# Last stage of a two-block perceiver rebuilt: one fused norm, rows kept in SBUF, eight MLP groups beside the sending, results weighted and scattered per expert

**Profiler page.** One profiled execution on the slowest core, in us unless ns is written; L12 is line 12 of the kernel. 1 busy time (PEld: TensorE's weight loads), 2 busy tenths in 40 slices (PEclk: granted clock), 3 DMA queues, 4 the chain that ended last, 5 costly groups with the idle time before them and its releaser, 6 DMA issues. The chain is left out here.

```text
span 1256.8 us, 30139 instructions
## 1 busy us (share of the span) xinstructions
PE 925.1 (74%) x11588; PEld 650.3 (52%) x11588; DVE 650.1 (52%) x2091; ACT 484.4 (39%) x846; POOL 316.1 (25%) x317
## 2 busy tenths in 40 slices
PE   5998667774999999995777876787688588108920
PEld 2554446664677777772545554455456366005620
DVE  3444257775566666643666754666765564510012
ACT  2443155542544444432445452544434233103400
POOL 2110043332111111102222210422321454360045
PEclk9889678877999999995899887888888699558965
DMA  6787500003000000002332410000000100013323
GB/s 241 278 284 267 205 3 2 0 2 113 24 1 1 1 0 1 1 1 77 121 110 76 126 36 18 2 2 1 0 2 3 51 0 1 21 46 101 109 69 90
DMA packets 37558, 78.09 MB, mean 62 GB/s; under 512 B 3912, under 2 KB 20936, under 8 KB 36936
## 3 DMA queue, kind: packets, MB, share of 16 engines
q1 hardware_dynamic: 33744, 68.28, 16.0%
q0 software_dynamic: 3712, 8.40, 2.4%
HBM read 68.27 MB, written 8.39 MB: 61 GB/s over the span
## 5 line engine op out<-in xcount | busy, mean ns | idle before, releaser
L193 POOL TENSOR_SCALAR variance<-moments 128x4 f32<-128x4 f32 x64 | 14.7, 230 | 567.7 <-DVE moments L172 567.0
L1095 PEld LDWEIGHTS bank<-ew,f_hidden 128*128 128x128 f32 x1024 | 124.1, 192 | 29.7 <-issue 29.7
L1153 ACT ACTIVATE f_hidden<-bank,small 128x512 f32<-128x512 f32 x128 | 87.4, 688 | 103.9 <-PE bank L1084 102.1
L1095 PE MATMUL bank<-ew,f_hidden 128*128 128x128 f32 x1024 | 124.3, 275 | 0.0
L1084 PE MATMUL bank<-f_zT,ew 128*128 128x512 f32 x256 | 123.7, 607 | 0.0
L1254 DVE SCALAR_TENSOR_TENSOR X<-bank,f_share,X 128x128 f32<-128x128 f32 (+1 forms) x256 | 72.0, 344 | 95.2 <-PE bank L1095 95.2
L184 DVE TENSOR_SCALAR Z<-X,moments,rstd 128x128 f32 (+1 forms) x160 | 82.8, 580 | 30.6 <-POOL rstd L195 30.5
L318 PE MATMUL bank<-KX,QX 128*128 128x128 f32 x512 | 81.9, 308 | 0.7 <-issue 0.5
L417 PE MATMUL bank<-const,Z 128*128 128x128 f32 x128 | 29.8, 377 | 68.0 <-DVE Z L184 67.7
L318 PEld LDWEIGHTS bank<-KX,QX 128*128 128x128 f32 x512 | 69.2, 210 | 16.4 <-issue 15.5
L436 ACT ACTIVATE QX<-qT,const 128x512 f32<-128x512 f32 x96 | 64.4, 715 | 17.0 <-POOL qT L1814 8.6
(11 more groups left out here) (213 smaller groups left out, 1839.5 us busy)
## 6 DMA issues: line engine op xcount, KB each, us to landing
keysT<-ctxT_dram SPq DMA_DIRECT2D x64, 514.0 KB, 6.1
c_keysN<-ctxN_dram SPq DMA_DIRECT2D x32, 512.0 KB, 6.0
f_w<-g_w_dram SPq DMA_DIRECT2D x16, 256.0 KB, 3.6
ew<-f_w_dram SPq DMA_DIRECT2D x2, 1024.0 KB, 11.4
rowspace_dram<-zeros SPq DMA_DIRECT2D x1, 2048.0 KB, 9.7
f_places<-rowspace_dram SPq DMA_DIRECT2D x8, 256.0 KB, 3.2
results_dram<-f_result POOLq DMA_DIRECT2D x8, 256.0 KB, 3.9
out_dram<-X SPq DMA_DIRECT2D x8, 256.0 KB
```

Of the source, the lines that this page charges most:

```text
L1095: mm = nc.tensor.matmul(bank[6 + k][:, t * D:(t + 1) * D], hidden[:, e % 4, f, t * P:(t + 1) * P], ew2[:, at:at + D], start=(f == 0), stop ...
L1153: nc.scalar.activation(hidden[:, e % 4, f, :], bank[2 + 2 * (e % 2) + f][:, :], ACT.Gelu, bias=W("f_b1")[:, 2 * e + f:2 * e + f + 1]).then ...
```

**Old kernel.**

- time, median of 3 runs: 1246.18 us (1244.6 to 1250.9)
- span of the profiled execution: 1256.8 us
- TensorE busy in the span: 925.1 us, 74%
- GpSimd busy in the span: 316.1 us, 25%
- first and last send issued (L2131): 1085.89 and 1126.24 us
- first rows of the experts requested (L2220): 1131.63 us
- first gather issued (L2335): 1207.71 us
- a 256 KB load of rows, issue to landing: 3.2 us

**Reference program.**

```python
x = x + _L1_ffn_ref(_layernorm(x), ...)

def _L1_ffn_ref(x, attn_nw, attn_nb, wg, inter_w, inter_b, output_w, output_b, res_*...):
    residual = x.reshape(S, M)                      # S = 4096, M = 128
    attn_out = layer_norm(residual, attn_nw, attn_nb)           # a second norm, eps 1e-12
    combine, dispatch = top1_gate(attn_out, wg, capacity)       # 8 experts, 512 places each, first come
    dispatched = einsum('sec,sm->ecm', dispatch, attn_out)
    h = gelu(einsum('ecm,emi->eci', dispatched, inter_w) + inter_b[:, None, :])   # 128 -> 512
    expert_out = einsum('eci,eim->ecm', h, output_w) + output_b[:, None, :]       # 512 -> 128
    moe_out = einsum('sec,ecm->sm', combine, expert_out)
    rh = gelu(attn_out @ res_inter_w + res_inter_b)             # a dense MLP of the same size
    res_mlp_out = rh @ res_output_w + res_output_b
    coef = softmax(attn_out @ res_coef)
    return res_mlp_out * coef[:, :1] + moe_out * coef[:, 1:] + residual
```

**Modification.** The stage becomes one block without barriers inside, unrolled. The two norms are fused: both reciprocal deviations come from one set of moments, and X is updated by a scale and a shift on ACT. The normalised rows of all 32 tiles stay in SBUF (Z2), each with two more columns, the token's number and its weight; they are sent without a copy as rows of 520 bytes (gain and bias are applied after the rows come back). The dense MLP of all eight groups is issued after the gate, beside routing and sending, with two buffers for the hidden layer. All expert weights are loaded once at the stage's start. Each expert's results are multiplied by the rows' weight and scattered to the token's row in `results`, which is then read in straight loads. `rowspace` and `results` are cleared in the third stage, with the numbers of spare rows in the added columns.

```diff
 # experts_0, sync: clearing
+sp.dma_start(a["rowspace"][0:E1 * CAP, D:ROW].rearrange("(p r) d -> p r d", p=P),
+             C("blank").rearrange("p (r d) -> p r d", d=2)).then_inc(places_cleared, 16)
+sp.dma_start(a["results"][0:TOKENS, :].rearrange("(p r) d -> p r d", p=P),
+             zeros[:, :].unsqueeze(1).to_broadcast([P, TOKENS // P, D])).then_inc(places_cleared, 16)
 # experts_1, sync
+sp.dma_start(w1[:, :, :], a["g_w1"].rearrange("e p f -> p e f")).then_inc(w1_loaded, 16)
+sp.dma_start(w2[:, :, :, :]...).then_inc(w2_loaded, 16)
...
+for k in range(2):
+    sp.wait_ge(rows_sent[k], 16 * TILES // 2)
+for e in range(E1):
+    sp.dma_start(places[:, e, :, :], rowspace[e * CAP:(e + 1) * CAP, :]...).then_inc(places_loaded[e % 2], 16)
...
+for k in range(2):
+    sp.wait_ge(rows_returned[k], 16 * TPG * E1 // 2)
+for g in range(GROUPS):
+    sp.dma_start(fetched(g)..., results[g * GT:(g + 1) * GT, :]...).then_inc(fetched_loaded[g], 16)
+for g in range(GROUPS):
+    sp.wait_ge(x_final, g + 1)
+    sp.dma_start(tiles[:, g * TPG:(g + 1) * TPG, :], x_group(g)).then_inc(x_out, 16)
 # tensor
+transpose_z(0)
+for g in range(1, GROUPS):
+    transpose_z(g)
+    gates(g - 1)
+gates(GROUPS - 1)
+up_group(0)
+count()
+for g in range(1, EARLY):
+    up_group(g)
+    if g == EARLY - 1:
...
+        transpose_places(0)
+    down_group(g - 1)
+transpose_places(1)
+up_expert(0)
+down_group(EARLY - 1)
+for e in range(E1):
+    if e + 1 < E1:
+        up_expert(e + 1)
+    if e + 2 < E1:
+        transpose_places(e + 2)
+    down_expert(e)
 # scalar
+for g in range(GROUPS):
+    copy_zT(g)
+    if g >= 2:
+        pass_x(g - 2)          # four activations: X = X * scale + shift
+act.wait_ge(low_ready, 2)
+nc.scalar.activation(prob[:, :, :], prob[:, :, :], ACT.Exp).then_inc(exp_done, 1)
+nc.scalar.activation(coef[:, :, :], coef[:, :, :], ACT.Exp).then_inc(exp_done, 1)
+pass_x(GROUPS - 2)
+pass_x(GROUPS - 1)
+gelu_group(0)
...
 # vector
+moments_of(0)
+for g in range(GROUPS):
+    if g + 1 < GROUPS:
+        moments_of(g + 1)
+    normalise(g)
+... routing: one-hot first, then places, then the weights into Z2[:, :, D + 1] ...
+for g in range(EARLY):
+    weigh_residual(g)
+for e in range(E1):
+    keep_result(e)             # add b2, multiply by places[:, e, :, D + 1]
+for g in range(EARLY):
+    finish(g)
 # gpsimd
+nc.gpsimd.tensor_scalar(spread1[:, g, 0, :], variances, 1e-5, None, ALU.add)...
+nc.gpsimd.tensor_scalar(spread1[:, g, 1, :], variances, 1.0 + 1e-12, 1e-17, ALU.mult, ALU.add)...
+nc.gpsimd.tensor_tensor(rstd1[:, g, :, :], spread1[:, g, :, :],
+                        C("minushalf").unsqueeze(1).to_broadcast([P, 2, TPG]), ALU.pow)...
...
+for n in range(TILES):
+    nc.gpsimd.indirect_dma_start(rowspace[:, :], bass.IndirectOffsetOnAxis(ap=sent[:, n:n + 1], axis=0),
+                                 Z2[:, n, :], None).then_inc(rows_sent[n % 2], 16)
+wait_alone(pool, ids_ready, 1)
+for e in range(E1):
+    wait_alone(pool, result_ready, e + 1)
+    for t in range(TPG):
+        nc.gpsimd.indirect_dma_start(results[:, :], bass.IndirectOffsetOnAxis(ap=ids[:, e, t:t + 1], axis=0),
+                                     result[:, e % 2, t, :], None).then_inc(rows_returned[e % 2], 16)
```

More of the change, by code:

```diff
@@ L42 @@
 CAP = TOKENS // E1
+ROW = D + 2
+EARLY = GROUPS
 def columns(widths):
@@ L1859, in experts_1 @@
[L1859 to L1867, removed]
+                Z2 = sb("Z2", [P, TILES, ROW])
@@ L1868, in experts_1 @@
+                zT2 = sb("zT2", [P, GROUPS, GT])
+                residual = sb("residual", [P, GROUPS, GT])
+                hidden = sb("hidden", [P, 2, 4, GT])
+                w1 = sb("w1", [P, E1, F1])
+                w2 = sb("w2", [P, E1, 4, D])
+                b2 = sb("b2", [P, E1, D])
+                places = sb("places", [P, E1, TPG, ROW])
                 placesT = sb("placesT", [P, 2, GT])
                 result = sb("result", [P, 2, TPG, D])
-                fetched = sb("fetched", [P, 2, TPG, D])
@@ L1871, in experts_1 @@
[L1871 to L1890, removed]
@@ new lines, in experts_1 @@
+                stats1 = sb("stats", [P, TILES, 6])
+                moments1 = sb("moments", [P, TILES, 2])
+                spread1 = sb("spread", [P, GROUPS, 2, TPG])
+                rstd1 = sb("rstd", [P, GROUPS, 2, TPG])
+                scale1 = sb("scale", [P, TILES])
+                shift1 = sb("shift", [P, TILES])
+                ids = sb("ids", [P, E1, TPG], U32)
+                sent = sb("sent", [P, TILES], U32)
+                coef = sb("coef", [P, TILES, 2])
+                rowspace, results = a["rowspace"], a["results"]
@@ new lines, in experts_1 @@
+                slots_ready, weights_ready, ids_filled, coef_ready = (sem(n) for n in (
+                    "slots_ready", "weights_ready", "ids_filled", "coef_ready"))
+                w1_loaded, w2_loaded, b2_loaded = sem("w1_loaded"), sem("w2_loaded"), sem("b2_loaded")
+                up_ready = [sem(f"up_ready{f}") for f in range(4)]
+                gelu_done = [sem(f"gelu_done{f}") for f in range(4)]
+                down_ready = [sem(f"down_ready{k}") for k in range(2)]
+                rows_sent = [sem(f"rows_sent{k}") for k in range(2)]
@@ new lines, in experts_1 @@
+                places_loaded = [sem(f"places_loaded{k}") for k in range(2)]
+                placesT_ready, placesT_copied = sem("placesT_ready"), sem("placesT_copied")
+                residual_copied, residual_biased, residual_weighted, x_added = (sem(n) for n in (
+                    "residual_copied", "residual_biased", "residual_weighted", "x_added"))
+                ids_ready, result_biased, result_ready = sem("ids_ready"), sem("result_biased"), sem("result_ready")
+                rows_returned = [sem(f"rows_returned{k}") for k in range(2)]
@@ new lines, in experts_1, with group_of, fetched, job_of_group @@
+                fetched_loaded = [sem(f"fetched_loaded{g}") for g in range(GROUPS)]
+                x_final = sem("x_final")
+                zT_bank = [bank[0], bank[6]]
+                def group_of(ap, g):
+                    return ap[:, g, :].rearrange("p (t d) -> p t d", t=TPG)
+                def fetched(g):
+                    return zT2[:, g, :]
+                def job_of_group(g):
+                    return g if g < EARLY else g + E1
+                def job_of_expert(e):
+                    return EARLY + e
@@ new lines, in emptied, with _, transpose_z, gates @@
+                def emptied(j):
+                    if j < EARLY:
+                        return residual_copied, j + 1
+                    if j < EARLY + E1:
+                        return result_biased, j - EARLY + 1
+                    return residual_copied, j - E1 + 1
+                with nc.Block() as block:
+                    @block.sync
+                    def _(sp):
+                        sp.dma_start(w1[:, :, :], a["g_w1"].rearrange("e p f -> p e f")).then_inc(w1_loaded, 16)
+                        sp.dma_start(w2[:, :, :, :].rearrange("p e c d -> p (e c) d"),
+                                     a["g_w2"].rearrange("e (c p) d -> p (e c) d", p=P)).then_inc(w2_loaded, 16)
+                        sp.dma_start(b2[:, :, :], a["g_b2"].rearrange("e d -> (e d)").partition_broadcast(P)
+                                     .rearrange("p (e d) -> p e d", d=D)).then_inc(b2_loaded, 16)
+                        for k in range(2):
+                            sp.wait_ge(rows_sent[k], 16 * TILES // 2)
+                        for e in range(E1):
+                            sp.dma_start(places[:, e, :, :], rowspace[e * CAP:(e + 1) * CAP, :].rearrange("(t p) d -> p t d", p=P)
+                                         ).then_inc(places_loaded[e % 2], 16)
+                            if e % 2:
+                                for k in range(2):
+                                    sp.wait_ge(places_loaded[k], 16 * (e // 2 + 1))
+                        for k in range(2):
+                            sp.wait_ge(rows_returned[k], 16 * TPG * E1 // 2)
+                        for g in range(GROUPS):
+                            if g < EARLY:
+                                for f in range(4):
+                                    sp.wait_ge(up_ready[f], job_of_group(g) + 1)
+                            sp.dma_start(fetched(g).rearrange("p (t d) -> p t d", d=D),
+                                         results[g * GT:(g + 1) * GT, :].rearrange("(t p) d -> p t d", p=P)
+                                         ).then_inc(fetched_loaded[g], 16)
+                        tiles = out.rearrange("b s d -> (b s) d").rearrange("(t p) d -> p t d", p=P)
+                        for g in range(GROUPS):
+                            sp.wait_ge(x_final, g + 1)
+                            sp.dma_start(tiles[:, g * TPG:(g + 1) * TPG, :], x_group(g)).then_inc(x_out, 16)
+                        sp.wait_ge(x_out, 16 * GROUPS)
+                    @block.tensor
+                    def _(pe):
```

(211 more changed lines are left out.)

401 lines of the change are left out of this document (66 added, 335 removed).

**After the run.** The edit saved 7.6% of the run time.

The kernel after the change took 1154.48 us (median of 4 runs, 1147.94 to 1162.3) against 1248.39 us before: a ratio of 0.924, 95% interval 0.919 to 0.929, or 94 us less. The forecast was 1163 us, 1148 to 1184.

The account below looks back on a forecast made before the run. The prediction saw the last stage as a row of phases, each with one busy engine. Front, routing, sends beside the MLP, experts and tail summed to 195 us instead of 280, removing 85 us: 1163 us expected, 1148 to 1184.

Parts of the forecast that it names:

- the front would fall to one fused norm a group: Front of the last stage: with the MLP taken out, one norm for each group remains, 2.7 to 3 us each.
- the scatters hide under the experts: Experts: each expert's four scatters take 5.2 us of GpSimd, below TensorE's 8 us, so they add no time.
- the 49 us after the last result of the kernel before: Old kernel's tail: after the experts end at 1201.74 us, the gathers were said to take another 49 us on GpSimd.
- the stage at 195 us: Whole last stage: summed to 195 us, where it took 280 us before, removing 85 us.
- 10 us for the last scatters and about 20 for loads and stores: Tail: last scatters 10 us, then 2 MB read and 2 MB stored in straight transfers, about 20 us.
- From the first transposes of the experts' rows to the last product I had 72 us: Experts: two MLP downs and eight experts, put at 71 us with the transposes, from + 91 to + 163.
- The front was 27.1 us, not 30: Front: eight groups of fused norm and the filling give 30 us, with about 2 us for each pow.
- routing took 14.4 us, not 13: Routing, between front and first send: still about 13 us, because the weights are ready before the sends start.
- the sends took 44 us, not 42: Sends: the first at stage + 43 us, the last at + 85.
- the first expert can start 91 us into the stage: End of sending: the places lie in SBUF at about + 91 us, from where the experts' work remains.
- eight MLP groups of 7.4 us: TensorE beside the sends: eight MLP groups of 7.4 us last about as long as the sending, so both end together.
- indirect transfers of 3.3 us: Strongest way to slower, in sends and scatters: 3.3 us per transfer instead of 1.29, giving about 1275 us; slower had chance 0.02.

**Why the prediction was right, and where its sum was off.**

**The main cause.** The kernel became 94 us faster (1248.4 to 1154.5 us) for two reasons. The front of its last stage no longer runs two norms in turn in one loop with the dense MLP: it runs one fused norm, and TensorE's 60 us of MLP lie beside routing and sending. And GpSimd's 40 us of indirect transfers at the end lie under the experts. In the trace the stage lost 92.8 us: 67.7 between its first moments and the first send (109.2 to 41.6 us), 29.0 after the last result (54.4 to 25.4 us), while the part between grew by 3.9 us (116.5 to 120.4 us). That part now holds two products of the MLP (9.5 us); against them, TensorE no longer waits for rows between experts (4.7 us before).

**The first 67.7 us need two parts of the change together.** The prediction said that the front would fall to one fused norm a group, since the MLP moves beside the sending. Runs with one part alone show how the two depend on each other, by the time from the stage's first moments (the means and variances of the first group) to the first send:

| | MLP in the norms' loop | MLP after the gate, beside routing and sending |
|---|---|---|
| two norms in turn | 109.2 us (kernel before) | 82.6 us (two norms put back into the new stage) |
| one fused norm | 100.1 us (fused norm put into the old kernel) | 41.6 us (kernel after) |

The fused norm alone gives 9.2 us, the new stage with two norms 26.6 us, both 67.7 us, so 31.9 us come only with both. The right column also has the other parts of the change (no barriers, no copy before the sends); no run takes these apart from the moved MLP, but routing, where they stood, took 14.7 us before and 14.4 after. Before, the norms' round trips between DVE and GpSimd and the MLP on TensorE took nearly the same time a group: of the loop's 10.06 us TensorE waited only 1.12 for the norm. With the norm fused alone, TensorE's 9.11 us set the loop; with the MLP moved alone, the norms' 7.99 us did. In the kernel after, a group of the front takes about 2.5 us. By the clock, the fused norm alone made the old kernel 0.6% faster, and two norms in the new stage cost 41 us (one run).

**The overlap is real.** When the sends were held back until six of the eight MLP groups were done, the kernel took 1190.3 us (one run), 36 us more, as was expected of that run. In the kernel after, TensorE is busy for 40.0 of the first 40 us of sending, where it had done nothing before.

**The tail.** The prediction had the scatters hide under the experts, since 5.2 us of GpSimd for an expert are less than TensorE's 8 us; it measured 5.0 us in a cadence of 7.45 us. With results stored straight and gathered at the end instead, the kernel took 1176.9 us, 22 us more, and the stage's end 26 us more. One reading was too coarse: of the 49 us after the last result of the kernel before, which I put down to the gathers, they took 40.6; another 6.0 passed before the first was issued.

**Sizes that were off.** I put the stage at 195 us, and it took 187.4. Most of the difference lies at its end. From the last product to the end of the span I had 10 us for the last scatters and about 20 for loads and stores; they add to 30, though my sum left 32. It took 26.8 us (1125.4 to 1152.2): 8.6 to the end of the last scatter and 18.2 for the straight loads, additions and stores, which overlap. From the first transposes of the experts' rows to the last product I had 72 us, and it took 69.3, because an expert's cadence was 7.45 us and not 8, though one MLP product there took 5.74 us instead of 3.73. The front was 27.1 us, not 30, as GpSimd's pow of eight columns took 1.66 to 1.81 us and not 2. Against these, routing took 14.4 us, not 13, since the counting on TensorE stands behind the first MLP product, and the sends took 44 us, not 42, as DVE held some of them up (last section). The forecast that the first expert can start 91 us into the stage was met, at 91.2 us, but in part by luck: front, routing and sends were off by -2.9, +1.4 and +2 us, which nearly cancel.

**One step did not hold.** I had eight MLP groups of 7.4 us (two product times read from the experts) end together with the sending. TensorE ran out of work 81.6 us into the stage and waited 9.6 us for the rows:

```profile
PE bank L2021 <- DMA f_places<-rowspace_dram: 9.6, 1, 9.6
```

The order of its work shows why (the first product of the last group, the transposes of the first expert's rows, the second products of the last two groups):

```profile
1042.81 3.60 PE L1990 MATMUL bank<-f_zT,rw 128*128 128x512 f32 x8
1056.05 1.09 PE L2021 MATMUL bank<-const,f_places 128*128 128x128 f32 x4 [9.64 <-DMA f_places<-rowspace_dram]
1056.93 5.74 PE L2001 MATMUL bank<-rw,f_hidden 128*128 128x128 f32 x32
...
1066.38 3.73 PE L2001 MATMUL bank<-rw,f_hidden 128*128 128x128 f32 x32
```

Two of the eight second products stand behind those transposes. I had counted them twice, 7.4 us in all: among the eight groups beside the sending, and again in what remains after it. That a group took 7.0 us and not 7.4 is worth less than 3 us in all. Neither product needs a row that is sent, so issued ahead of the transposes they could fill at most about 7.5 us of the wait (an estimate, twice 3.73 us); no run tried it.

So the sending, not the MLP, sets when the experts start. The way to a slower kernel that I named, indirect transfers of 3.3 us, did not come: rows of 520 bytes went out at about 1.38 us a transfer beside the MLP and the scatters at 1.26 us.

**What to carry to other kernels.**

Where two chains of nearly the same length share a loop, shortening one gives little: look for the length of the other before you count the gain, and for idle time of its engine elsewhere (here 48.6 us of TensorE during the sends) into which it can move. Here an indirect transfer cost the issuing engine the same whether it scattered or gathered (0.96 us), so choose the direction that lies beside other work: scatter each result as it is made and read back straight, rather than gather when all is done.

**What the runs showed of the hardware.**

Some sends were held up by DVE. In the kernel after, a transfer that began while DVE was working on two tensors in SBUF took 1.04 to 1.47 us instead of 0.96; in GpSimd's and DVE's timeline:

```profile
1014.40 0.96 POOL L2262 DMA_INDIRECT rowspace_dram<-f_Z,f_sent  x1 [0.30 <-issue]
...
1015.60 0.69 DVE L2153 TENSOR_TENSOR f_residual<-f_residual,small 128x512 f32<-128x512 f32 x1 [4.86 <-ACT f_residual L2089]
...
1015.66 1.46 POOL L2262 DMA_INDIRECT rowspace_dram<-f_Z,f_sent  x1 [0.30 <-issue]
...
1016.33 0.69 DVE L2156 TENSOR_TENSOR f_residual<-f_residual,f_coef 128x512 f32<-128x512 f32 x1
1017.05 0.69 DVE L2161 TENSOR_TENSOR X<-X,f_residual 128x512 f32<-128x512 f32 x1
...
1017.43 1.15 POOL L2262 DMA_INDIRECT rowspace_dram<-f_Z,f_sent  x1 [0.31 <-issue]
```

In all 13 such cases (12 sends and one scatter) the transfer ended 0.83 us after the DVE operation that was running at its start: here 1016.29 and 1017.12 us for the first long send, 1017.74 and 1018.58 for the second. So it grew with what was left of that operation, as if its last 0.83 us could begin only once DVE was done. With the sends held back behind six MLP groups, where they seldom met such an operation, the 32 took 31.3 us against 34.5. Gathers were held up alike (1.43 us beside an addition of two SBUF tensors, in the kernel with the gathers put back). Beside an operation with one input in PSUM nothing was: in an earlier stage of the kernel after, each of eight gathers that began while DVE subtracted an SBUF tensor from a PSUM bank took 0.94 us, as here.

```profile
589.15 0.69 DVE L340 TENSOR_TENSOR S<-bank,top 128x512 f32<-128x512 f32 x1
...
589.29 0.94 POOL L1586 DMA_INDIRECT c_memory<-ctx_dram,c_keyid  x1 [0.53 <-issue]
```

The Trainium skill, page "SBUF — State Buffer", section "SBUF: two separate sides", says that a DVE operation with two inputs in SBUF and a GpSimd operation that reads SBUF hold one pair of ports in turn, for a whole instruction. For GpSimd's transfers the trace agrees: they end 0.83 us after the operation, though they began 0.06 to 0.49 us into it. That a transfer holds up DVE in turn is not seen here: the DVE product that ran from 1016.33 us, wholly inside a send, took the usual 0.69 us.

TensorE's granted clock, as a share of full speed, was 0.50 in the new front, the lower level of 1.2 GHz: there eight gate products took 1.72 us, where they took 0.96 in the loop of before with the MLP between them (granted 0.91). After the 9.6 us wait for the experts' rows the granted clock was 0.63 over the next 7 us, and a group's down product took 5.74 us instead of 3.73.
